# Products with unread results on TensorE in the first three strips of a windowed-attention and token-mixing kernel

### What is the reference?

```python
# --- layer 0 ---
x = x + _L0_conv_ref(_gn(x), Wq, Wk, Wv, rel_h, rel_w)      # x: [4, 128, 64, 64]
# --- layer 1 ---
t = _to_tokens(x)
t = t + _L1_attn_ref(_ln_t(t), theta, phi, w1, b1, w2, b2, g1, be1, g2, be2)
t = t + _L1_ffn_ref(_ln_t(t), sigma, phi, M_u, M_phi_plus, M_phi_minus, log_weights, gumbel)
...
# in _L0_conv_ref: q, k, v are 1x1 projections of x, k and v unfolded into 7x7 windows
kp = jnp.concatenate([kh + rel_h, kw + rel_w], axis=1)
scores = (qg * kp).sum(axis=2)          # 8 groups of 16 channels
attn = jax.nn.softmax(scores, axis=-1)
out = jnp.einsum('bghwn,bgchwn->bgchw', attn, vp)
```

### What was edited?

A new function issues n bf16 products of a 128x128 identity with 352 columns, into the columns of the attention's output bank that the outputs do not fill (they take 136 of 512). Nothing reads the results. It is called in strips 0, 1 and 2 only: 4 products at each of three places within Q's projection and 6 behind it, 10 in step 0, 6 more in step 1, and in the later steps some between the two half transposes (4 in strips 0 and 1, 2 in strip 2) and 2 behind the second. In strip 2 those stop after step 3. Its wait is for the attention's outputs that share the bank to have been read.

```diff
+        def pe_unread(pe, i, u, n):
+            if n:
+                wait(pe, "out_read", 4 * i + max(0, (u - 2) // 2))
+            for _ in range(n):
+                pe.matmul(psO[:, 512 - SPARE:], pers["identb"][:], pers["hotA"][:].rearrange("p h w -> p (h w)")[:, 0:SPARE],
+                          start=True, stop=True)
...
         def pe_project(pe, i, ffn, fin):
...
+                if not fin and m in (7, 11, 15):
+                    if m == 15:
+                        mm.then_inc(S["q_ready"], 1)
+                    pe_unread(pe, i, 0, 4)
...
-            else:
-                mm.then_inc(S["q_ready"], 1)
...
             mm.then_inc(S["q_ready"], 1)
+            if not fin:
+                pe_unread(pe, i, 0, 6)
...
             for u in range(10):
                 if att and u < 8:
                     pe_scores(pe, i, u)
+                if att and not fin and u == 0:
+                    pe_unread(pe, i, u, 10)
+                if att and not fin and u == 1:
+                    pe_unread(pe, i, u, 6)
                 if att and 1 <= u <= 8:
                     pe_turn(pe, i, u - 1, 0)
+                if att and not fin and 1 <= u <= (8 if i < 2 else 3):
+                    pe_unread(pe, i, u, 4 if i < 2 else 2)
...
                 if att and 1 <= u <= 8:
                     pe_turn(pe, i, u - 1, 1)
+                if att and not fin and 1 <= u <= (8 if i < 2 else 3):
+                    pe_unread(pe, i, u, 2)
...
+SPARE = 352
```

### What does the profiler show before the change?

The page is one execution under the profiler, slowest core; times in us unless marked ns, Lnnn a source line. Parts: engine busy times, 40 slices in busy tenths (PEclk is TensorE's granted clock), DMA queues, the critical chain, the costliest instruction groups (busy, mean ns, idle before and its releaser), DMA issues. The chain is left out here.

```text
span 993.7 us, 25615 instructions; the slowest of 8 cores (982.9 to 993.7 us)
## 1 busy us (share of the span) xinstructions
PE 826.0 (83%) x10080; PEld 672.5 (68%) x10080; DVE 639.5 (64%) x2188; ACT 513.4 (52%) x1205; POOL 501.5 (50%) x631
## 2 busy tenths in 40 slices
PE   0688969999999899998999886907998998989854
PEld 0466746757878577686786654707888888888754
DVE  3447485252466663665645735434999999999982
ACT  2354344365473755637546431204777777777740
POOL 4110152243625537245273363220999999999970
PEclk9775755659999899799997877957999999999996
DMA  6252140000001001010000000016000100000002
GB/s 152 78 144 45 43 60 12 1 2 13 1 2 29 1 3 28 1 28 1 2 18 1 8 11 6 20 31 209 15 12 8 13 7 13 8 11 9 10 10 49
DMA packets 45048, 27.62 MB, mean 28 GB/s; under 512 B 31344, under 2 KB 40704, under 8 KB 44416
## 3 DMA queue, kind: packets, MB, share of 16 engines
q1 hardware_dynamic: 41936, 25.18, 11.2%
q10 hardware_dynamic: 2992, 0.80, 0.5%
HBM read 19.10 MB, written 4.78 MB: 24 GB/s over the span
## 5 line engine op out<-in xcount | busy, mean ns | idle before, releaser
L1814 DVE SCALAR_TENSOR_TENSOR cm_A<-cm_ring,s_V,cm_A 128x256 f32<-128x256 f32 x336 | 160.1, 476 | 0.6
L604 PE MATMUL st_psF<-k_w2T,st_h 128*128 128x128 f32 x1024 | 156.3, 304 | 0.5 <-DVE st_late L879 0.5
L1814 DVE SCALAR_TENSOR_TENSOR cm_B<-cm_ring,s_V,cm_B 128x256 f32<-128x256 f32 x320 | 152.3, 476 | 0.0
L604 PEld LDWEIGHTS st_psF<-k_w2T,st_h 128*128 128x128 f32 x1024 | 136.7, 210 | 20.9 <-issue 19.9
L804 DVE CUSTOM_DVE_ANT_0 st_Sm<-st_psS,k_mask 128x196 f32<-128x196 f32 x256 | 77.0, 356 | 93.1 <-PE st_psS L520 85.2
L709 ACT COPY st_PT<-st_psT 98x512 f32<-98x512 f32 x128 | 74.9, 585 | 111.2 <-PE st_psT L537 111.0
L1870 POOL TENSOR_TENSOR cm_PA<-cm_PA,cm_ZA 128x512 f32<-128x512 f32 x80 | 102.1, 1277 | 52.2 <-ACT cm_ZB L1751 52.2
L537 PE MATMUL st_psT<-k_ident,st_Pr 128*98 128x128 f32 x512 | 100.8, 331 | 18.9 <-ACT st_PT L709 15.4
L1663 PE MATMUL cm_ring<-s_mhl,cm_X1hi 128*128 128x128 f16 (+1 forms) x1152 | 102.6, 218 | 14.7 <-DVE cm_B L1814 13.5
L1663 PE MATMUL cm_ring<-s_mhl,cm_X0hi 128*128 128x128 f16 (+1 forms) x1152 | 102.8, 219 | 12.1 <-DVE cm_B L1814 11.3
L701 ACT ACTIVATE st_Pr<-st_Sm,st_nmax 128x196 f32<-128x196 f32 x256 | 96.3, 449 | 14.1 <-DVE st_nmax L804 14.0
(11 more groups left out here) (322 smaller groups left out, 1506.1 us busy)
## 6 DMA issues: line engine op xcount, KB each, us to landing
pr_x<-in_x_dram SPq DMA_DIRECT2D x4, 512.0 KB, 10.3
st_strip<-in_x_dram SPq DMA_DIRECT2D x8, 256.0 KB, 3.4
s_f<-table_f SPq DMA_DIRECT2D x1, 2048.0 KB, 9.9
st_h<-in_L_ffn_M_phi_plus_dram SPq DMA_DIRECT2D x16, 128.0 KB, 3.1
st_h<-n_L_ffn_M_phi_minus_dram SPq DMA_DIRECT2D x16, 128.0 KB, 3.3
u_dram<-st_uhl SPq DMA_DIRECT2D x64, 32.0 KB
fw_u<-u_dram SPq DMA_DIRECT2D x8, 256.0 KB, 6.8
s_f2g<-table_f SPq DMA_DIRECT2D x1, 2048.0 KB, 13.9
```

The costliest lines, as they stand in the source:

```text
L604: mm = pe.matmul(psF[:, r * P:(r + 1) * P], h[:, f, r * P:(r + 1) * P], tok["w2T"][:, f, :], start=(f == 0 and r == 0), stop=(f == FT - 1) ...
L1814: v.scalar_tensor_tensor(out=sums(s), in0=term(z, i), scalar=value, in1=so_far, op0=ALU.mult, op1=ALU.add).then_inc(d_summed, 1)
```

### What were the times without the change?

| what | value |
| --- | --- |
| time, median of 3 runs (lowest to highest) | 1017.0 us (994.54 to 1017.31) |
| the profiled execution's own time | 995.38 us |
| its span, slowest of 8 cores | 993.7 us (cores 982.9 to 993.7) |
| TensorE matmul busy | 826.0 us (83%) |
| VectorE busy | 639.5 us (64%) |
| ScalarE busy | 513.4 us (52%) |
| GpSimd busy | 501.5 us (50%) |
| mean granted TensorE clock, that core | 0.861 |

### What happened to the run time?

Faster: a run takes 2.5% less time than it did.

The changed kernel took 967.58 us (median of 4 runs, 966.04 to 972.69). Against the kernel before, the ratio is 0.9748, with a 95% interval from 0.9721 to 0.9775. Some runs of the kernel before were disturbed and are left out of the ratio, which rests on its runs of 991.76 and 994.54 us; the times and ratios of the experiments leave out such runs too. The profiled execution took 967.81 us, with a span of 966.0 us (cores 954.9 to 966.0) and a mean granted clock of 0.925 on the slowest core, against 0.861 before.

What follows compares the result with a forecast made beforehand. TensorE at half its clock was taken to set the pace in the first strips; gains of 10, 2, 8 and 2 us less 3 us made 19 us off the profiled 995.4 us: 977 us, between 963 and 998 us.

Steps and rivals of the forecast that it cites:

- its mechanism: First strips: unread products keep TensorE busy, so it is granted the full clock instead of 0.50.
- two terms of its sum: Strip 1's last steps and keys, 8 us, and strip 2 from step 4, 2 us.
- The step's price: Middle step of strip 0: 5.6 us becomes 3.9 us at full clock, with six products added, four filling a 0.77 us wait.
- The wait in strip 1: From strip 0's end until GpSimd's cosines arrive, the chain does not depend on TensorE, which waits 4.87 us behind VectorE.
- strip 1's last steps: Last steps and keys of strip 1, beginning cold after the wait: 8 us gained.
- Strip 2: Gain of 2 us from step 4 on; before that, a chain like strip 1's.
- The other side that was named: Clock stays at 0.50 through the steps; each product costs about 0.3 us, and the kernel ends at about 1012 us.

### Why was the prediction right, and where its sum was too small?

The forecast of 977 us, between 963 and 998 us, holds the measured 967.58 us, and its mechanism is the one that the runs show; two terms of its sum were too small.

**The main cause.** The gain is TensorE's clock in the steps of the first strips. The unread products filled TensorE's waits and the granted clock in strip 0's steps went from 0.50 (1.2 GHz) to 1.00 (2.4 GHz); the scores of a step went from 0.96 to 0.60 us and the products with V from 1.92 to 1.13 us. With every product cut from 352 to 32 columns, in the same places and with the same waits, the clock stayed at 0.50, a step took 5.64 us, and the kernel 990.1 us (0.9971 of before), where the change gives 0.9748. With the products in the steps alone the ratio was 0.9777, and with those in Q's projections alone 0.9996. The Trainium skill, "TensorE: Matmul & The Clock Gate", section "What's actually happening", says that "the default state is throttled, and activity releases the throttle". These runs agree as far as the wide products go, with 1.00 in steps that stood at 0.50 without them; with the narrow ones TensorE was busy for 7.34 of 8 us in the same steps, and the clock stayed at 0.50.

**The step's price was right where TensorE sets the pace.** The forecast had a step of 5.6 us become 3.9 us, four of six products hidden in the 0.77 us wait for ScalarE. The timeline shows 3.91 us for one step, and 0.159 us per product at full clock (ten of them from 57.67 to 59.26 us). The forecast took 0.15 to 0.25 us per product from a row of 490 columns in 0.37 us; by columns that row gives 0.27 us, so the row did not carry the price that came out. It also did not see that VectorE would then end some steps: one lasts 4.97 us, behind VectorE's filter work, and the five steps from 63.02 to 85.33 us last 4.5 us on average.

**Strip 0 came out as summed.** The forecast's 10 us for the steps and 2 us for the next strip's keys behind them, less 3 us for the products in the projection, made 9 us; from one projection to the next the strip went from 63.4 to 54.2 us. The timelines give 9.4 us for the steps, 2.2 us for the keys and a cost of 2.4 us for the products in the projection; without those, strip 0 took 51.7 us.

**The wait in strip 1 held.** The forecast said that strip 1's first steps gain nothing, because VectorE waits there for GpSimd's cosines. That stretch went from 34.7 to 34.0 us on the slowest core. Without any unread product in it, at a clock of 0.79, it took 34.4 us.

**The step that failed: strip 1's last steps were undersized.** The forecast gave them and their keys 8 us, as they "begin cold after the wait". They gave 10.9 us (40.4 to 29.5 us), and on every core the stretch fell from 40 or 41 us to 29 or 30 us. The cold start is real, with scores of 0.96 us at 134.32 us, but the products with V are at full speed at 138.47 us, some 4 us later; in the kernel before, the clock stayed at 0.50 through all these steps.

**Strip 2 was undersized on the slowest core.** The forecast counted 2 us, from step 4 on, and nothing before it, as it took the first steps to wait for GpSimd's chain as in strip 1. The strip gave 4.9 us (63.5 to 58.6 us). From step 4 on it gave 2.7 us. Steps 0 to 3 gave 1.5 us more: TensorE did not wait behind that chain there (its longest wait was 0.69 us, for ScalarE), and its products with V took 1.91 us before and take 1.13 us now. The projection gave the last 0.7 us. The steps' gain is firm, as they took 45.8 us on all eight cores. The projection's was luck: on four cores its clock was 0.69, it took 16.7 us, and the strip 63.4 us, no better than on five of the cores before.

Together the four stretches gave 25.6 us on the profiled slowest cores where 19 were summed, which is most of the way from the forecast 977 us to the measured 967.58 us; the rest of the difference between the profiles lies ahead of strip 0, in an unchanged program. The other side that was named, a clock that stays at 0.50, did not come about with products of 352 columns; with narrow ones it did.

### What carries over to other kernels?

Where TensorE sets the pace at half its clock, work that nobody reads can pay, if most of it fits into waits that are there already: in a step, four of six products stood in a 0.77 us wait, and the step fell from 5.6 us to between 3.9 and 5.0 us. Price such a filler stage by stage, and on every core: here the same 18 products cost 2.4 us in a projection that already ran at full clock; in one that had run at 0.73 they gave 0.7 us on the four cores where the clock then held, and cost 4.1 us on the four where it did not. They were worth nothing where another engine's chain set the time. Do not read the clock off the busy share; look at the granted clock itself.

### What did the runs show of the hardware that was not expected?

A busy share did not foretell the clock. TensorE was busy 7.34 of 8 us at a clock of 0.50 (narrow products) and 6.60 of 8 us at 1.00 (the change), both in strip 0's steps.

The same program was not granted the same clock on every core. In the change's profile, windows of 17 us over strip 1's projection show 1.00 on five cores and 0.69 to 0.77 on cores 1, 2 and 3; here core 0 and then core 1:

```profile
93.00:110.00 17.00, 16.83 (x164) 12.96 (x162) 10.32 (x27) 5.01 (x11) 2.49 (x3) 1.00 0.43 93
...
93.00:110.00 17.00, 17.00 (x107) 13.36 (x106) 9.40 (x24) 3.25 (x6) 3.67 (x5) 0.69 0.29 63
```

On core 1 strip 1's first stretch took 37.1 us (97.24 to 134.37 us), against 34.0 us on the slowest core and 34.4 us without any products there. So on these three cores, where the products did not hold the clock, the stretch was some 3 us longer. The same happened in strip 2's projection, on these three and on core 7. None of the four was the slowest core. Why they were granted less was not found out.
